# Routing work of VectorE placed in seven pieces at quarter ends, and two splits of x moved later in their pair

## The edit

The two blocks of routing after pair 4 (groups and turns of the first layer's experts) and after pair 6 (those of the fourth layer, and the tables) are cut into seven pieces. They stand now at the ends of quarters: in pair 4 at the ends of quarters 1 and 2, in pair 6 at the ends of 2 and 3, in pair 8 at the ends of 1, 2 and 3 (quarters are counted from 0). The instructions in the pieces are the same. Beside that, VectorE's two low parts of x, which stood in quarter 0 of a pair, are made at the ends of quarters 1 and 2. ScalarE's, GpSimd's, SyncE's and TensorE's programs are the same as before.

```diff
--- before.py
+++ after.py
@@ -1413,16 +1413,21 @@
                 TS(end0[:, :], places[0:1, 0, :], float(NR0 + EARLY), 2.0, ALU.add, ALU.mult)
                 done(TS(end3[:, :], places[0:1, 1, :], float(G3 + 1), None, ALU.add))
 
-            def route_experts(which):
-
-
-                for a, n, turn_of in ((0, NR0, turn0), (1, G3, turn3))[which:which + 1]:
-                    v = passed[:, 0:n * (E - 1)].rearrange("b (n k) -> b n k", n=n)
-                    done(TT(v, iota_slot[:, 0:n].unsqueeze(2).broadcast_to([NB, n, E - 1]),
-                            ends[:, a, 0:E - 1].unsqueeze(1).broadcast_to([NB, n, E - 1]), ALU.is_ge))
-                    done(TT(v, v, present[:, a, 0:E - 1].unsqueeze(1).broadcast_to([NB, n, E - 1]), ALU.mult))
-                    done(dve.tensor_reduce(ended[:, 0:n], v, AX.X, ALU.add))
-                    done(dve.tensor_copy(turn_of[:, :], ended[0:1, 0:n]))
+            def passed_groups(a):
+
+                n = (NR0, G3)[a]
+                return passed[:, 0:n * (E - 1)].rearrange("b (n k) -> b n k", n=n), n
+
+            def route_passed(a):
+                v, n = passed_groups(a)
+                done(TT(v, iota_slot[:, 0:n].unsqueeze(2).broadcast_to([NB, n, E - 1]),
+                        ends[:, a, 0:E - 1].unsqueeze(1).broadcast_to([NB, n, E - 1]), ALU.is_ge))
+                done(TT(v, v, present[:, a, 0:E - 1].unsqueeze(1).broadcast_to([NB, n, E - 1]), ALU.mult))
+
+            def route_group_turns(a, turn_of):
+                v, n = passed_groups(a)
+                done(dve.tensor_reduce(ended[:, 0:n], v, AX.X, ALU.add))
+                done(dve.tensor_copy(turn_of[:, :], ended[0:1, 0:n]))
 
             batch, flag, part = (tab[k] for k in range(3))
             whole, odd = (tab[k].bitcast(I32) for k in (3, 4))
@@ -1435,12 +1440,13 @@
                     dve.tensor_copy(weight0[half, :], turn_ps[0][half, SLOTS + j:SLOTS + SLOTS0:2])
                 TS(batch, turn_ps[0][0:1, 0:SLOTS], float(NONE), None, ALU.add).then_inc(route_read, 1)
 
-            def route_tables():
-
+            def route_sources():
                 done(dve.tensor_copy(slot_row, iota_slot[0:1, 0:SLOTS3]))
                 dve.wait_ge(route_read, 2)
                 TS(source[:, :], batch, float(NB - 1), None, ALU.min)
                 done(dve.tensor_copy(whole, batch))
+
+            def route_parts():
                 done(TS(odd, whole, 1, None, ALU.bitwise_and))
                 done(TS(whole, whole, 1, None, ALU.logical_shift_right))
 
@@ -1449,6 +1455,7 @@
                 done(op)
                 done(TT(part, whole, flag, ALU.add))
 
+            def route_dests():
                 done(TS(flag, batch, float(NONE), float(NB), ALU.is_ge, ALU.mult))
                 done(TT(part, part, flag, ALU.add))
                 TS(place[:, :], part, float(NONE), None, ALU.min)
@@ -1457,6 +1464,23 @@
                 done(TS(f3, f3, 1.0 / NB, None, ALU.mult))
                 done(TT(f3, f3, slot_row[:, :], ALU.mult))
                 TT(dest3[:, :], b3_, f3, ALU.add).then_inc(tables_ready, 1)
+
+            def routing_in_pair(pair, q):
+
+                if (pair, q) == (0, 1):
+                    route_passed(0)
+                elif (pair, q) == (0, 2):
+                    route_group_turns(0, turn0)
+                elif (pair, q) == (1, 2):
+                    route_passed(1)
+                elif (pair, q) == (1, 3):
+                    route_group_turns(1, turn3)
+                elif (pair, q) == (2, 1):
+                    route_sources()
+                elif (pair, q) == (2, 2):
+                    route_parts()
+                elif (pair, q) == (2, 3):
+                    route_dests()
 
 
             def split_x(g, p, xset=1):
@@ -1513,8 +1537,6 @@
                 else:
                     hidden_lo_shared(1, 2 * g - 1)
                 mix(1)
-                for p in range(1 if last else 2):
-                    split_x(g + 2 + p, p, xset=1 - xset)
                 for q in range(1, 4):
                     hidden(q % 2, 2 * g + q, turned=2 * g if first and q == 1 else None)
                     mix(2 * q)
@@ -1525,6 +1547,9 @@
                         else:
                             add_pair(g - 2)
                     mix(2 * q + 1)
+                    if q == 1 or q == 2 and not last:
+                        split_x(g + 1 + q, q - 1, xset=1 - xset)
+                    routing_in_pair((g - FIRST) // 2, q)
 
             def add(g, p):
 
@@ -1589,12 +1614,8 @@
             route_turns()
             route_read_sums()
             pair_shared(FIRST, 1, first=True)
-            route_experts(0)
             for i, g in enumerate(range(WFIRST, EARLY - 2, 2)):
                 pair_shared(g, i % 2, mixes_from=8 * i)
-                if i == 0:
-                    route_experts(1)
-                    route_tables()
             pair_shared(EARLY - 2, 0, last=True)
             group(S0, 0, after_shared=True)
             dve.wait_ge(zeros_made, 1)
```

## The computation

```python
def _gemma_mlp(x, gate_w, up_w, down_w):
    g = jnp.einsum('bsh,hi->bsi', x, gate_w)
    u = jnp.einsum('bsh,hi->bsi', x, up_w)
    return jnp.einsum('bsi,ih->bsh', jax.nn.gelu(g, approximate=True) * u, down_w)

# _L0: x (64, 64, 256), router_logits = cond_8 (64, 8), skill_gate/up (8, 256, 1024), skill_down (8, 1024, 256)
rw = jax.nn.softmax(router_logits.astype(jnp.float32), axis=-1)
w, sel = jax.lax.top_k(rw, 2)
w = w / w.sum(axis=-1, keepdims=True)
dense_w = jnp.zeros((B, E), x.dtype).at[jnp.arange(B)[:, None], sel].add(w)
out = sum over e of dense_w[:, e] * _gemma_mlp(x, gate[e], up[e], down[e])
out = out + _gemma_mlp(x, shared_gate, shared_up, shared_down)

# _L1: a weight of its own for each sequence ("mix"), from 8 weights and cond_8
masked_w = weight * mask[None, :, :]
w_bot = jnp.einsum('bg,got->bot', y, masked_w)
return jnp.einsum('bnt,bot->bno', x, w_bot) + bias

# _L3: one expert for each sequence, by argmax of cond_8
```

## The kernel as it stood

| what | before |
| --- | --- |
| median of 3 runs | 1289.53 us (1287.38 to 1290.69) |
| profiled execution, its own time | 1287.52 us |
| its span in the trace | 1285.9 us |
| TensorE (PE) busy | 1238.6 us, 96% |
| VectorE (DVE) busy | 677.8 us, 53% |
| ScalarE (ACT) busy | 507.9 us, 39% |
| GpSimd (POOL) busy | 485.7 us, 38% |
| mean granted TensorE clock | 0.987 |

### One profiled run, no edit

How to read it: one execution, slowest core, us unless ns; L and a number is a source line. 1 busy time by engine, 2 the same in 40 slices (tenths; PEclk the granted TensorE clock), 3 DMA queues, 4 the chain that set the end, 5 groups by cost and what they waited for, 6 DMA issues and landing times.

```text
span 1285.9 us, 29552 instructions
## 1 busy us (share of the span) xinstructions
PE 1238.6 (96%) x8128; PEld 1125.3 (88%) x8129; DVE 677.8 (53%) x1190; ACT 507.9 (39%) x937; POOL 485.7 (38%) x331
## 2 busy tenths in 40 slices
PE   8987999999999999999999999999999996999998
PEld 6987998888888888888888888999999994877887
DVE  5777565445454454454545444566666652433333
ACT  4354532222222222222222222354554442655554
POOL 2265589208062071542626530100000007888300
PEclk8998999999999999999999999999999998999999
DMA  7258983103122021221313220133333246544211
GB/s 213 74 170 250 279 254 89 55 16 94 33 67 60 12 80 47 52 75 33 94 32 95 53 73 16 33 104 93 94 100 98 97 135 211 142 133 128 80 49 42
DMA packets 133303, 123.85 MB, mean 96 GB/s; under 512 B 64768, under 2 KB 115200, under 8 KB 133248
## 3 DMA queue, kind: packets, MB, share of 16 engines
q0 software_dynamic: 18288, 66.59, 16.8%
q1 hardware_dynamic: 114960, 56.56, 16.2%
HBM read 97.42 MB, written 25.69 MB: 96 GB/s over the span
## 4 chain that ended last, share of the span: by engine, by line
PE 84%; SPq 6%; DVE 3%; issue 3%; POOL 1%; DMA 1%; ACT 1%; DVEq 0%; ACTq 0%; POOLq 0%
PE bank L580 15%; PE bank L581 15%; PE bank L582 15%; PE bank L632 5%; PE bank L634 5%; PE bank L633 5%; PE bank L617 5%; PE bank L939 4%; PE bank L960 2%; SPq L350 2%; PE bank L676 2%; PE bank L678 2%; PE bank L677 2%; SPq L345 2%; SPq L358 1%
## 5 line engine op out<-in xcount | busy, mean ns | idle before, releaser
L1474 DVE TENSOR_TENSOR FS<-bank,FS 128x512 f32<-128x512 f32 x200 | 138.1, 690 | 275.6 <-PE bank L582 224.0
L404 POOL TENSOR_TENSOR Wh<-raw,one 128x1024 fp32r<-128x1024 f32 x79 | 150.4, 1903 | 297.9 <-PE bank L634 283.1
L1016 ACT ACTIVATE FS<-bank 128x512 f32<-128x512 f32 x200 | 119.5, 598 | 326.2 <-PE bank L582 325.8
L580 PE MATMUL bank<-Wh,RS 128*128 (+1 forms) x576 | 227.4, 395 | 2.7 <-DVE RS L1464 1.7
L581 PE MATMUL bank<-Wl,RS 128*128 (+1 forms) x576 | 226.9, 394 | 0.0
L582 PE MATMUL bank<-Wh,RS 128*128 (+1 forms) x576 | 225.4, 391 | 0.0
L406 POOL TENSOR_TENSOR Wl<-raw,Wh 128x1024 fp32r<-128x1024 f32 x79 | 191.2, 2420 | 6.2
L632 PE MATMUL bank<-Wh,RS 128*128 (+1 forms) x576 | 174.1, 302 | 0.0
L634 PE MATMUL bank<-Wh,RS 128*128 (+1 forms) x576 | 162.2, 282 | 0.0
L633 PE MATMUL bank<-Wl,RS 128*128 (+1 forms) x576 | 162.0, 281 | 0.0
L1023 ACT ACTIVATE RS<-bank 128x512 fp32r<-128x512 f32 x144 | 86.2, 599 | 172.2 <-PE bank L617 172.2
(11 more groups left out here) (202 smaller groups left out, 2516.1 us busy)
## 6 DMA issues: line engine op xcount, KB each, us to landing
raw<-in_w POOLq DMA_DIRECT2D x87, 512.0 KB, 4.2
mixes<-acc SPq DMA_DIRECT2D x16, 1024.0 KB, 10.9
raw<-mixes POOLq DMA_DIRECT2D x32, 512.0 KB, 4.6
FS<-in_xT SPq DMA_DIRECT2D x200, 64.0 KB, 2.3
acc<-in_b SPq DMA_DIRECT2D x8, 640.0 KB, 6.8
acc<-x SPq DMA_DIRECT2D x72, 64.0 KB, 2.1
out_rows<-FS SPq DMA_DIRECT2D x72, 64.0 KB, 2.0
acc<-in_x SPq DMA_DIRECT2D x32, 128.0 KB, 2.9
```

The costliest lines, as they stand in the source:

```text
L404: pool.tensor_tensor(hi, raw[:, k, :], ones_like(PIECE), ALU.mult).then_inc(done, 1)
L580: pe.matmul(ps, ah, bh, start=(i == 0), stop=False)
L1016: act.activation(gl[h], gate_ps[h][:, :], ACT.Gelu_apprx_tanh).then_inc(gelu_done, 1)
L1474: TT(hid[h], up_ps[h][:, :], gl[h], ALU.mult).then_inc(hid_done, 1)
```

## Measured

New time over old: 0.9965, so close to no change.

The changed kernel takes 1283.8 us (median of 14 runs, 1280.68 to 1285.43), the kernel before 1287.82 us over its own 14 runs (1284.21 to 1290.69). The ratio is 0.9965 with a 95% interval of 0.9956 to 0.9975: 4.0 us faster, a small change and a clear one. The profiled execution took 1285.18 us, its span is 1283.6 us.

A forecast was written before the change was run, and what follows sets the result against it. TensorE, 96% busy, was taken to set the end, so its waits come back there. About 12 us gained less 7 us given back by late spills made 5 us faster: 1284 us, range 1275 to 1291.

The forecast's parts named there:

- 12 won less 7 given back: Whole kernel: about 12 us gained from TensorE's waits, 7 us returned through late spills in SyncE's queue, net 5 us faster.
- three waits of 2.5 us: At each of three pairs, 2 us of waiting for a late spill's buffer, with 0.5 us of clock.
- The idle time of TensorE that could be won: Before pairs 6 and 8 and in pair 10: TensorE idle 12.6 us together, low clock about 4.7 more.
- What would stay of it: Pieces with a low part beside them exceed the idle time: about 3.5 us of waits in pair 4, 2 in 8 and 10.
- The order in SyncE's queue: First spill issued about 6 us behind quarter 2's hidden values, landing at 14; buffer needed about 11 behind them: 2 us wait.
- Where the 7 us are given back: At each of three pairs, waits for late spills of 2 us plus 0.5 of clock, 7 us given back.
- The clock term: 0.5 us of clock added to the 2 us spill wait at each of three pairs.
- The strongest way to the other side: Spills land 11.4 us after issue instead of 8.0; each pair waits 5 us with a low clock behind it: 1294 us.
- the theory of late stores alone: Pieces-alone run: loss comes from spills behind loads held by late low parts; about 1280 us, 3 to 4 below changed kernel.

## Looking back

### Why the prediction was right in its sum, and where its steps missed

**The outcome and its cause.** The kernel became 4.0 us faster (1287.82 to 1283.8 us, ratio 0.9965, 0.9956 to 0.9975). Two effects of opposite sign make that up. TensorE no longer stands behind VectorE's blocks of routing work, nor in pair 10 behind the low parts of x, and the two together are worth 10 to 11 us. Counted in each trace from the start of pair 4, the changed kernel is 10.9 us ahead of the kernel before at the start of pair 12 (its lead); at group 17, behind the last pair, the lead is 10.7 us when the second effect is removed and 3.0 us with it. And the later low parts of x hold up SyncE's load of the next x and the stores of the mixes that stand behind it in SyncE's program, so that ScalarE (14.5 us) and VectorE (5.9 us) wait for a staging buffer, and TensorE for their copies; that gives back 7.6 us in the traces and 5.4 us in the medians. With two of the four stores put ahead of that load in SyncE's order, and nothing else changed, the kernel took 1278.4 us, 9.5 us less than the kernel before and 5.4 us less than the changed kernel, and no engine waited for the stores. The same order of stores on the kernel before made no difference (ratio 0.9996, 0.9981 to 1.001), so it is worth something only where the late low parts hold them up. The low parts moved alone made the kernel before slower, 1292.46 us (ratio 1.0037), with 15.8 us of ScalarE's waits for the stores.

**The time.** Forecast were 1284 us and a net gain of 5 us, as 12 won less 7 given back. Measured are 1283.8 us and 4.0 us. That the times agree within 0.2 us is in part luck: the forecast started from 1289.53 us, the median of three runs, which is 1.7 us above the 1287.82 us of all 14, and its gain was 1 us too large; the two errors work against each other. Its three waits of 2.5 us also make 7.5 us, not 7.

**The idle time of TensorE that could be won.** The forecast counted 12.6 us of idle time and 4.7 us of low clock in three stretches, and took them as time on the path that sets the end, since TensorE was 96% busy. The traces bear that out: the same three stretches of time now have 2.5 us of idle time (0.66 + 1.64 + 0.21) with the full clock granted, and the lead was 10.8 us at pair 8 and 10.9 us at pair 12.

**What would stay of it.** The forecast kept 3.5 us of waits in pair 4 and 2 us in the pairs 8 and 10 together. Pair 4 gained 2.9 us of the 5 us that stood behind it, so some 2 us stayed. Pair 10 shows no disturbance: it takes 20.96 us, as a pair without waits, instead of 25.3. Pair 8 was mis-sized: with no wait for the stores it still takes 25.7 us, 4.7 us more than such a pair, and the changed kernel, which takes 26.8 us, is slower there than the kernel before (22.6 us). TensorE waits 1.9 us for VectorE's copy in it, with a granted clock of 0.91 from 110 to 130 us. The pieces are longer than they had been in one block: the work on the tables took 5.8 us there (97.56 to 103.4 us) and 10.2 us in three pieces. VectorE and GpSimd at the end of pair 8 in the changed kernel:

```profile
115.21 0.25 DVE L1459 TENSOR_SCALAR routing<-routing 1x208 f32<-1x208 f32 x1
...
115.89 2.46 DVE L1461 TENSOR_SCALAR place<-routing 1x208 int32<-1x208 f32 x1
118.27 0.18 DVE L1464 TENSOR_SCALAR routing<-routing 1x72 f32<-1x72 f32 x1
```
```profile
115.86 2.37 POOL L442 TENSOR_TENSOR Wl<-raw,Wl 64x1024 fp32r<-64x1024 f32 x1 [4.34 <-ACT Wl L1035]
```

The instruction of 2.46 us had taken 0.26 us in the kernel before; it now starts 0.03 us behind a GpSimd operation and ends 0.12 us behind its end. Three pieces in pair 8 each met such an operation (2.50, 2.46 and 2.46 us). In the block one instruction of this work had met a GpSimd operation (a copy of 72 elements, 2.37 us). The forecast took the pieces' lengths as they were in the block. The Trainium skill, SBUF — State Buffer, section Who interferes with whom, says that VectorE's `tensor_scalar` and copies in their two-port modes and GpSimd share a port pair, and that the one that issues second is blocked for the whole instruction of the other. These rows agree with that; no run here takes the GpSimd operations away.

**The order in SyncE's queue.** This step was right in kind, and it is what a reader of the diff alone misses, since SyncE's program is unchanged. The forecast put the first store of pair 6 some 6 us behind VectorE's making of the hidden values of quarter 2 and its landing 8 us later, at 14; measured are 7.4 us and 5.8 us, at 13.2. Its buffer was wanted 12.4 us behind them, not 11. The forecast's own 14 and 11 would make a wait of 3 us where it wrote 2; VectorE waited 0.9 us there.

**Where the 7 us are given back.** The sum was right and the places were not. The forecast took 2.5 us at each of three pairs, 0.5 us of it for a low clock. In the traces the changed kernel takes longer than the one with two stores ahead by 1.1 us over pair 8, 0.5 us over pair 10 (which takes 20.96 and 20.51 us), 5.2 us over pair 12, and 0.8 us from pair 14 to group 17: 7.6 us together. The clock term did not come in pair 12, where the granted clock stayed at 1.00 from 142 to 160 us; the one low clock, 0.91 from 110 to 130 us in pair 8, is with TensorE's wait for VectorE. Pair 12 pays twice. VectorE in it:

```profile
142.76 0.69 DVE L1525 COPY acc<-bank 128x512 f32<-128x512 f32 x1 [2.08 <-DMA mixes<-acc]
...
155.83 0.69 DVE L1525 COPY acc<-bank 128x512 f32<-128x512 f32 x1 [2.51 <-DMA mixes<-acc]
```

The first is for the first of four buffers, the second for the third, two quarters later. The forecast looked only at the first store; the third one in the same queue, also late, was left out. (Pair 8 waits twice too, but VectorE only for 0.9 and 0.4 us.) In pair 10 there was no wait, very likely since pair 8 ran long and gave the stores time: with only the low parts moved, pair 8 takes 22.6 us instead of 26.8, and VectorE waits 2.6 us for a store in pair 10. And 3.7 us of waiting fell on an engine that the forecast did not look at: GpSimd's memset, behind the pairs, waits for a store, and VectorE waits for the memset.

**The strongest way to the other side** was 5 us of waiting in each pair with a low clock behind it, for 1294 us. The waits of single pairs reached 5.2 us in pair 12 alone.

**What did not follow.** With the low parts back in quarter 0 of their pair and the routing pieces kept, the theory of late stores alone would have given 1280 us; the kernel took 1285.71 us, 2 us less than the kernel before. No engine waits for a store in it, but VectorE waits 2.85 us for ScalarE's high parts in pair 6 and makes both low parts ahead of hidden values in the pairs 6, 8 and 10. From pair 4 to pair 14 it takes 110.7 us, the changed kernel with its late stores 113.4, and the one with two stores ahead 106.6: so the early low parts cost 4.1 us there, the late ones with stores behind them 6.8 us. Its lead of 7.8 us at pair 14 falls to 5.0 us at group 17 (4.6 us in a second trace), where VectorE waits for GpSimd's memset. The two traced executions, of 1281.51 and 1283.99 us, were 6.0 and 3.5 us shorter than the traced one of the kernel before, but the median is only about 2 us lower; where the longer executions lose the rest stays open, since none of them was traced.

### What to carry to other kernels

When an instruction that releases a buffer moves later, follow the release into the queue of the engine that waits for it, and look at everything that stands behind that wait: here loads of 64 and 128 KB held up 1 MB stores, though SyncE's program had not been touched. Work cut into pieces to fit into another engine's idle time must be priced with the neighbours that it will meet there, not with the length that it had in its block. A wait that is removed at one place is worth what the next resource allows; count the lead at several marks along the trace, since the final difference of 4 us hid a gain of 9.5 us and a loss of 5.4 us by the medians (about 11 and 7.6 us in the traces).

### What the runs showed of the hardware

A VectorE instruction on one partition with 208 elements took 0.26 us in the kernel before and 2.46 us in the changed one, where it started 0.03 us behind a GpSimd operation of 2.37 us and ended 0.12 us behind its end. The first store of 1 MB landed 5.8 us after issue in the changed kernel and 8.0 us in the kernel before, while the median of all 16 is 10.9 us in both; what makes the difference was not tested. TensorE's clock did not follow its idle time alone: in the kernel before, 2.32 us idle in the stretch from 130 to 142 us went with a mean granted clock of 0.86, in the changed kernel 1.93 us idle from 110 to 130 us with 0.91, but 3.72 us idle from 142 to 160 us with 1.00.
